# Causal self-attention in 32-row TensorE tiles with reordered groups, and matmuls without a reader in the norms

**Trace summary.** How to read it: one execution, slowest core, us unless ns; L and a number is a source line. 1 busy time by engine, 2 the same in 40 slices (tenths; PEclk the granted TensorE clock), 3 DMA queues, 4 the chain that set the end, 5 groups by cost and what they waited for, 6 DMA issues and landing times. The chain is left out here.

```text
span 1638.1 us, 23901 instructions
## 1 busy us (share of the span) xinstructions
PE 1389.7 (85%) x8983; PEld 895.5 (55%) x8985; DVE 959.1 (59%) x2435; ACT 709.0 (43%) x1484; POOL 201.9 (12%) x196
## 2 busy tenths in 40 slices
PE   5789796889789887996889888997659799996998
PEld 4456453556456453664446544555424577775676
DVE  4567564654667645666467556676454477776333
ACT  2355422232365434554265444554324366664211
POOL 0233000200033011422024020421000000000000
PEclk9899897889899898999899999999869699998999
DMA  3100000110000000000000000000010200000000
GB/s 118 51 9 2 1 1 19 59 59 1 1 20 1 1 18 20 1 1 8 12 20 2 1 18 1 20 1 0 18 54 1 105 1 2 1 1 1 1 1 14
DMA packets 5433, 27.28 MB, mean 17 GB/s; under 512 B 656, under 2 KB 3024, under 8 KB 4560
## 3 DMA queue, kind: packets, MB, share of 16 engines
q1 hardware_dynamic: 5328, 25.79, 4.3%
HBM read 25.26 MB, written 0.52 MB: 16 GB/s over the span
## 5 line engine op out<-in xcount | busy, mean ns | idle before, releaser
L605 DVE TENSOR_REDUCE minus_max<-ps 128x2 f32<-128x256 f32 (+1 forms) x320 | 249.0, 819 | 102.6 <-PE ps L597 102.4
L887 ACT ACTIVATE scratch<-ps 128x512 f32<-128x512 f32 (+1 forms) x480 | 220.1, 538 | 176.3 <-PE ps L810 176.1
L869 POOL TENSOR_TENSOR k_head<-stacks,consts 128x512 f16<-128x512 f16 x140 | 145.0, 1040 | 540.9 <-remote 333.6
L595 PE MATMUL ps<-k_head,stacks 128*128 128x128 f16 (+3 forms) x640 | 163.9, 310 | 15.4 <-POOL k_head L869 11.1
L808 PE MATMUL ps<-stacks,k_head 128*128 128x512 f16 (+3 forms) x640 | 162.1, 308 | 4.7 <-DVE stacks L918 3.9
L1029 PEld LDWEIGHTS ps<-weights,hidden 128*128 128x128 f32 x1216 | 143.6, 192 | 25.6 <-issue 23.4
L1029 PE MATMUL ps<-weights,hidden 128*128 128x128 f32 x1216 | 144.2, 275 | 1.0 <-DVE hidden L1082 1.0
L597 PE MATMUL ps<-masks 128*128 128x128 bf16 x640 | 130.8, 224 | 0.0
L1082 DVE TENSOR_TENSOR hidden<-hidden,ps 128x512 f32<-128x512 f32 x88 | 60.4, 688 | 111.2 <-ACT hidden L1062 111.0
L810 PE MATMUL ps<-masks 128*128 128x128 bf16 x640 | 124.3, 223 | 0.0
L1062 ACT ACTIVATE hidden<-ps 128x512 f32<-128x512 f32 x88 | 52.6, 597 | 151.2 <-PE ps L1008 151.2
(11 more groups left out here) (283 smaller groups left out, 2479.2 us busy)
## 6 DMA issues: line engine op xcount, KB each, us to landing
weights<-in_l3f SPq DMA_DIRECT2D x1, 4184.0 KB, 12.8
weights<-in_l2a SPq DMA_DIRECT2D x5, 707.5 KB, 4.1
weights<-in_l1f SPq DMA_DIRECT2D x1, 3076.0 KB, 10.4
weights<-in_l2b SPq DMA_DIRECT2D x4, 768.5 KB, 4.3
weights<-in_l0f SPq DMA_DIRECT2D x1, 2756.0 KB, 9.5
weights<-in_l3x SPq DMA_DIRECT2D x1, 2126.0 KB, 7.8
weights<-in_l0x SPq DMA_DIRECT2D x1, 2114.0 KB, 10.0
weights<-in_l2f SPq DMA_DIRECT2D x1, 1616.5 KB, 8.0
```

The costliest lines, as they stand in the source:

```text
L595: nc.tensor.matmul(out[:, 0:(i + 1) * P], core.q_stack[:, c, b * S + i * P:b * S + (i + 1) * P], core.k_head[:, (u % 2) * HPC + 2 * pair + ...
L605: return core.nc.vector.tensor_reduce(core.minus_max[:, u % 2, i, first:first + HROWS + 1:HROWS], banks[:, :, 0:(i + 1) * P], AX.X, ALU.ma ...
L869: nc.gpsimd.tensor_tensor(core.k_head[:, (u % 2) * HPC + j, :], core.k_stack[:, c, b * S:(b + 1) * S], core.consts["stack_rows"][:, j:j + ...
L887: nc.scalar.activation(core.head_probs[:, (u % 2) * HPC + j, at:at + w], ps[:, bank, 0:w], ACT.Exp, scale=float(HD) ** -0.5).then_inc(exp_ ...
```

**Old kernel.**

| | before |
|---|---|
| median of 3 runs, us | 1640.5 (1639.19 to 1642.82) |
| profiled execution, us | 1640.09 |
| its span, us | 1638.1 |
| mean granted TensorE clock, share of full | 0.917 |
| TensorE matmul busy, us | 1389.7 (85%) |
| VectorE busy, us | 959.1 (59%) |
| ScalarE busy, us | 709.0 (43%) |
| GpSimd busy, us | 201.9 (12%) |

**Reference program.**

```python
def layernorm(x, w, b):
    mu = jnp.mean(x, axis=-1, keepdims=True)
    var = jnp.var(x, axis=-1, keepdims=True)
    return (x - mu) * jax.lax.rsqrt(var + EPS) * w + b
def rmsnorm(x, w):
    return x * jax.lax.rsqrt(jnp.mean(x * x, axis=-1, keepdims=True) + EPS) * w
# self-attention: 16 heads of 8 features, causal, 512 x 512 scores for each batch and head
def sdpa(q, k, v, bias):
    s = jnp.einsum('bhqd,bhkd->bhqk', q, k) * scale + bias
    p = jax.nn.softmax(s, axis=-1)
    return jnp.einsum('bhqk,bhkd->bhqd', p, v)
for l in range(4):                       # layer 2, N_LAYERS = 4
    h = rmsnorm(x, n1[l])
    q, k, v = jnp.split(h @ Wqkv[l].T + bqkv[l], 3, axis=-1)
    x = x + merge_heads(sdpa(rope(q), rope(k), v, causal_bias)) @ Wo[l].T + bo[l]
    x = x + cross_attention(rmsnorm(x, n2[l]), memory)
    h3 = rmsnorm(x, n3[l])
    x = x + jax.nn.silu(h3 @ Wg[l].T) * (h3 @ Wu[l].T) @ Wd[l].T
```

**Patch.** It replaces the masked copies of k by matmuls with 32 contraction rows, each in its head's own row tile of the array (`tile_position`). The mask of the row scores is added by four small matmuls for each head instead of one; the mask of the scores by key rows is dropped, and GpSimd zeroes the upper triangles of the exponentials (`affine_select`) before the products with v. The row scores run up to two groups ahead of the unit's end, and the 12 score tiles and the turned maxima of a unit go round a ring of three banks. The products with v of a unit go, but for the first part, into the first half of the next unit, the raw turn and the normalisation later in it. In every `norm` without work beside it, and in `rms_add`, TensorE is given matmuls of 512 columns in sets of four (`spin`), whose output nobody reads. Smaller edits keep bank 7 from being read after a spin. In the diff, from `self_attention` on, removed lines are left out as they stand in the listing above.

```diff
+def spin(core, n):
+    left, right = core.pick[:, 0, 0, :], core.pick[:, 1, :, :]
+    for _ in range(n):
+        core.nc.tensor.matmul(core.ps[:, SPIN_BANK, :], left, right, start=True, stop=True)
@@ -252,6 +263,16 @@
         def _(pe):
             if beside is not None:
                 beside.tensor(pe)
+            else:
+                spin(core, 4)
+                for k, half in enumerate(halves):
+                    pe.wait_ge(means_ready, half[-1] + 1)
+                    spin(core, 4)
+                if xt is None:
+                    pe.wait_ge(rstd_ready, len(halves))
+                    spin(core, 4)
+                    pe.wait_ge(scaled_by_vector, len(vectors))
+                    spin(core, 4)
             if xt is not None:
                 for n in range(NT):
                     if n in scalars:
...
             dve.wait_ge(added, 1)
+        @block.tensor
+        def _(pe):
+            spin(core, 4)
+            for n in (NTB, NT):
+                pe.wait_ge(means_ready, n)
+                spin(core, 4)
+            pe.wait_ge(rstd_ready, 1)
+            for n in (NTB, NT):
+                pe.wait_ge(scaled, n)
+                spin(core, 4)
@@ -584,23 +616,38 @@
 UNITS = B * NC
 GROUPS = 2 * NTB
 TILE_ORDER = (0, 3, 2, 1)
+GROUP_PAIRS = (1, 0, 1, 1, 0, 1, 0, 0)
+GROUP_TILES = tuple(TILE_ORDER[GROUP_PAIRS[:g].count(GROUP_PAIRS[g])] for g in range(GROUPS))
+def head_rows(j):
+    return slice(HROWS * j, HROWS * (j + 1))
 def row_scores(core, u, g, banks):
     nc = core.nc
-    b, c, pair, i = u // NC, u % NC, g // NTB, TILE_ORDER[g % NTB]
+    b, c, pair, i = u // NC, u % NC, GROUP_PAIRS[g], GROUP_TILES[g]
     for k in range(2):
-        out = banks[:, k, :]
-        nc.tensor.matmul(out[:, 0:(i + 1) * P], core.q_stack[:, c, b * S + i * P:b * S + (i + 1) * P],
-                         core.k_head[:, (u % 2) * HPC + 2 * pair + k, 0:(i + 1) * P], start=True, stop=False)
-        last = nc.tensor.matmul(out[:, i * P:(i + 1) * P], core.masks[:, 0, :], core.masks[:, 1, :], start=False, stop=True)
+        j = 2 * pair + k
+        nc.tensor.matmul(banks[:, k, 0:(i + 1) * P], core.q_stack[head_rows(j), c, b * S + i * P:b * S + (i + 1) * P],
+                         core.k_stack[head_rows(j), c, b * S:b * S + (i + 1) * P], start=True, stop=False,
+                         tile_position=(HROWS * j, 0))
+    for r in range(P // HROWS):
+        for k in range(2):
+            j = 2 * pair + k
+            last = nc.tensor.matmul(banks[:, k, i * P + HROWS * r:(i + 1) * P], core.row_masks[head_rows(j), 0, r, :],
+                                    core.row_masks[head_rows(j), 1, r, HROWS * r:P], start=False,
+                                    stop=(r == P // HROWS - 1), tile_position=(HROWS * j, 0))
     return last
 def row_maxima(core, u, g, banks):
-    pair, i = g // NTB, TILE_ORDER[g % NTB]
+    pair, i = GROUP_PAIRS[g], GROUP_TILES[g]
     first = ONE_ROW + 2 * pair * HROWS
     return core.nc.vector.tensor_reduce(core.minus_max[:, u % 2, i, first:first + HROWS + 1:HROWS],
@@ -664,16 +711,16 @@
                     nc.tensor.matmul(stack_bank(n), core.pick[:, 2 * i, c, :], core.high[:, i, half], start=True, stop=False)
                     nc.tensor.matmul(stack_bank(n), core.pick[:, 2 * i + 1, c, :], core.low[:, i, half], start=False,
                                      stop=True).then_inc(stacked, 1)
-                    if t >= 2:
-                        g = (t - 2) * NC + c
-                        if g == 0:
-                            pe.wait_ge(keys_masked, HPC)
-                            emptied(pe, 0)
-                        elif g == 1:
-                            pe.wait_ge(low_ready, 4)
-                        else:
-                            pe.wait_ge(max_ready, g - 1)
-                        row_scores(core, 0, g, row_banks(g)).then_inc(rows_ready, 1)
+                    if t >= 2 and c % 2 == 1:
+                        for g in ((t - 2) * NC + c - 1, (t - 2) * NC + c):
+                            if g == 0:
+                                emptied(pe, 0)
+                                emptied(pe, first_key_stack)
+                            elif g == 1:
+                                pe.wait_ge(low_ready, 4)
+                            else:
+                                pe.wait_ge(max_ready, g - 1)
+                            row_scores(core, 0, g, row_banks(g)).then_inc(rows_ready, 1)
@@ -738,10 +785,6 @@
             for n in range(2 * NC):
                 if by_vector(n):
                     evacuate(dve, n)
-            emptied(dve, first_key_stack)
-            for j in range(HPC):
-                nc.vector.tensor_scalar(core.k_head[:, j, :], core.k_stack[:, 0, 0:S], core.consts["stack_rows"][:, j:j + 1],
-                                        None, ALU.mult).then_inc(keys_masked, 1)
             low(3)
@@ -759,13 +802,26 @@
     nc, ps = core.nc, core.ps
-    ident, ident_b = core.consts["ident"], core.masks[:, 0, :]
-    mask_cols = core.masks[:, 2, :]
-    PLACE = {0: (4, 0, 0), 1: (5, 0, S), 3: (5, S - P, 2 * S - P), 2: (6, 0, 2 * S)}
-    PIECES = ((4, (0,), 0, S), (5, (1, 3), S, S), (6, (2,), 2 * S, S // 2))
-    with core.stage() as (block, (keys_masked, rows_ready, max_ready, max_turned, max_added, scores_ready, exp_ready,
+    ident = core.consts["ident"]
+    PLACE = {0: (0, 0), 1: (0, S), 3: (S - P, 2 * S - P), 2: (0, 2 * S)}
+    PIECES = (((0,), 0, S), ((1, 3), S, S), ((2,), 2 * S, S // 2))
+    TILES = len(PIECES) * HPC
+    QUARTERS = 4
+    FIRST_BANK, N_BANKS = 4, 3
+    KEY_TILES = (0, 1, 3, 2)
+    VALUE_PARTS = ((0, 0, S // 2), (0, S // 2, S), (1, P, S), (3, 3 * P, S), (2, 2 * P, S))
...
+    def place_of_tile(n):
+        return n + 1 + min((n + 2) // TILES, UNITS - 1)
+    def place_of_turn(u):
+        return 0 if u == 0 else (TILES + 1) * u - 2
...
+        def group(u, g):
+            return (u - 1) * GROUPS + g
+        def row_banks(n):
+            return ps[:, 2 * (n % 2):2 * (n % 2) + 2, :]
+        def ring_bank(place):
+            return ps[:, FIRST_BANK + place % N_BANKS, :]
+        def early(u, quarter):
+            first = GROUPS * (u + 1) + EARLY_GROUPS + 2 * quarter
+            return [divmod(n, GROUPS) for n in (first, first + 1) if n < GROUPS * UNITS]
         @block.tensor
         def _(pe):
+            def emptied(place):
+                before = place - N_BANKS
+                for u in range(UNITS):
+                    if before == place_of_turn(u):
+                        pe.wait_ge(max_added, u + 1)
+                        return
+                if before >= 0:
+                    pe.wait_ge(exp_ready, before - min((before + 1) // (TILES + 1), UNITS - 1))
             def maxima(u, g):
...
+                n = group(u, g)
                 if n >= 2:
                     pe.wait_ge(max_ready, n - 1)
...
+                row_scores(core, u, g, row_banks(n)).then_inc(rows_ready, 1)
             def turn_maxima(u):
...
+                pe.wait_ge(max_ready, GROUPS * u)
+                emptied(place_of_turn(u))
                 for i in range(NTB):
...
+                    last = nc.tensor.transpose(ring_bank(place_of_turn(u))[:, i * P:(i + 1) * P], core.minus_max[:, u % 2, i, :],
+                                               ident)
                 last.then_inc(max_turned, 1)
...
+            def scores(u, k):
+                b, c, j = u // NC, u % NC, k % HPC
+                n = u * TILES + k
+                if k == 0:
+                    pe.wait_ge(max_added, u + 1)
+                emptied(place_of_tile(n))
+                for kt in PIECES[k // HPC][0]:
+                    col, _ = PLACE[kt]
+                    w = S - kt * P
+                    last = nc.tensor.matmul(ring_bank(place_of_tile(n))[:, col:col + w],
+                                            core.k_stack[head_rows(j), c, b * S + kt * P:b * S + (kt + 1) * P],
+                                            core.q_stack[head_rows(j), c, b * S + kt * P:(b + 1) * S], start=True, stop=True,
+                                            tile_position=(HROWS * j, 0))
+                last.then_inc(scores_ready, 1)
+            def values(u, part):
                 b, c = u // NC, u % NC
...
+                if part == 0 and u >= 1:
+                    pe.wait_ge(attended_ready, u)
+                kt, lo, hi = VALUE_PARTS[part]
+                pe.wait_ge(masked, NTB * u + KEY_TILES.index(kt) + 1)
+                at = PLACE[kt][1] + lo - kt * P
+                for j in range(HPC):
+                    last = nc.tensor.matmul(ps[head_rows(j), 7, lo:hi], core.v_ones[:, b * NTB + kt, HPC * c + j, :],
+                                            core.head_probs[:, (u % 2) * HPC + j, at:at + hi - lo],
+                                            start=(part == 0), stop=(part == len(VALUE_PARTS) - 1),
+                                            tile_position=(0, HROWS * j), skip_group_check=True)
```

(118 more changed lines are left out.)

52 lines of the change are left out of this document (8 added, 44 removed).

**Effect.** Slower: a run takes 2.8% more time than it did.

| | before | after |
|---|---|---|
| median, us | 1640.46 | 1692.88 |
| runs, us | 1639.19 to 1642.82 | 1673.09 to 1704.95 |
| ratio after / before (95% interval) | | 1.0278 (1.0189 to 1.0366) |
| profiled execution / its span, us | 1640.09 / 1638.1 | 1704.95 / 1703.1 |
| mean granted TensorE clock | 0.917 | 0.851 |

The changed kernel is slower, and its runs differ by 32 us where those of before differ by 4.

What follows compares the result with a forecast made beforehand. TensorE was taken to set the pace in self-attention, with VectorE's 7.25 us a unit the floor after the change. Savings of 56 + 30 + 30 = 116 us gave 1525 us, between 1470 and 1590.

Steps and rivals of the forecast that it cites:

- shorter units of self-attention: Self-attention: units fall from 10 us to 8.6 us, 1.4 us less each, 56 us over 40 units.
- sooner starts and the projections: Self-attention starts without waiting for GpSimd's copies, and VectorE's copies in the projections go: 6 us a call, 30 us.
- 30 us from the norms: Unread matmuls keep the clock mostly up in TensorE's gaps: 1.5 us in each of some twenty norms and additions.
- the floor and the stalls: Self-attention unit: VectorE's 7.25 us of work become the lower bound, and stalls bring it to 8.6 us.
- The other side of the prediction: Self-attention masks cost 2.5 us a unit, spins delay turns: 60 us lost against 40 won, 1660 us; slower had chance 0.05.
- A delay of the turns by the unread matmuls: Spins hold up the turns; part of the slower case's 60 us loss, with no size of its own.

**Why the prediction was wrong, and where it was right.**

The prediction was 1525 us, between 1470 and 1590, as a sum of 56 us from shorter units of self-attention, 30 us from its sooner starts and the projections, and 30 us from the norms. The kernel took 1692.88 us in the median, 52 us more than the 1640.46 of before.

**The main cause.** In self-attention the matmuls that make the scores now contract over 32 rows of TensorE's array instead of 128, and for most of the time in which they run the granted clock is 1.2 GHz instead of 2.4. A unit of four heads, from one addition of the maxima on VectorE to the next, takes 8.96 us where the changed kernel has the full clock, 13.86 us where it has half, and took 10.02 us before. The cause was isolated by two kernels in the new order in which no two score matmuls overlap: with 128 rows the clock was 1.00 (units of 11.92 us), with 32 rows, and the small masks, in one tile 0.50 (20.77 us). And with only the score matmuls put into tiles, in the old order and with the old masks, the clock fell too, to means of 0.50 to 0.66 over a unit, and the kernel took 2137.06 us. From the first to the eighth addition of the maxima the five self-attentions took 369.6 us before, 31 of them at half clock, and 422.7 us in the profiled run after, 359 of them at half clock. What follows, up to the next norm, is longer too, 27.0 us against 19.1 in the first inner layer. About 1.5 us of that is the new order, which moves products behind the last addition: with 128-row scores, at full clock, it took 20.5 us.

**The step that failed** is the one that took the full clock for granted: "VectorE's 7.25 us become the floor; with stalls I expect 8.6 us, 1.4 us less, 56 us over 40 units". The window that it read showed 1.00 in self-attention, but with 128-row matmuls, and the prediction carried that clock over to another kind of matmul. It was 0.50 for 359 of the 422.7 us, and a unit took 13.86 us there and not 8.6. Units at half clock are bound by TensorE, busy for 10.00 of 10 us, and VectorE has 5.66 us.

**What was right.** At full clock a unit took 8.96 us against the 8.6 foreseen, so the floor and the stalls were nearly as thought. Of the sooner start a part is there: from the first to the second addition of the maxima it is 8.7 us instead of 13.1 to 14.2, about 5 us in each of five calls against 6 foreseen with the projections. But some of it is work put off to behind the last addition, and before the first addition nothing was won: from the norm it took 24.6 to 24.7 us in the inner layers, where the kernel before with the unread matmuls alone took 23.8 to 23.9. And the unread matmuls in the norms were sized well: put alone into the kernel before they gave 1613.16 against 1640.57 us, 27.4 us where 30 were foreseen. By subtraction the change to self-attention alone costs about 1692.9 - 1613.2 = 80 us, or 60 to 92 over its four runs. The lower clock accounts for more than all of this: with seven intervals of 8.7 + 6 x 8.96 = 62.5 us, which is an estimate from the units at full clock, a self-attention would be 11 us shorter than before up to its last addition and not 10.6 longer, and would lose about 1.5 us of that behind it.

**The other side of the prediction** named the right sign for a wrong reason. It was that 48 more small mask matmuls in a unit cost 2.5 us. With the masks of the row scores made by 16 matmuls of 128 rows instead of 64 of 32, a unit at half clock took 15.51 us instead of 13.86: beside 32-row scores the small ones were the cheaper ones, as they overlap, while a 128-row mask behind 32-row scores came about 0.1 us later than its columns ask for. Only beside 128-row scores did the small ones cost, in units of 11.92 us against 10.02 before, at full clock. A delay of the turns by the unread matmuls, which it also named, was there in one place: in the norm at the top of the layer loop, from its second pass on, twelve of them, issued late, stood 4.9 us in front of the turns, so that in the second pass it took 10.1 us instead of 6.4 from the norm's first statistics to the next matmuls. The other norms more than paid for it.

**What stays open.** What the clock goes by was not found. One unread 128-row matmul of 512 columns before each group of row scores left the clock at 0.50 with TensorE busy without a gap, and the kernel took 1972.28 us. The changed kernel has the full clock back in a part of every self-attention, and no run shows what brings it back; the kernel with all heads in one tile and the one with unread matmuls inside never had it between the first and the last addition of a self-attention. No kernel kept tiles, overlap and full clock together, so that a unit of 8.96 us throughout was seen only in stretches.

**What to carry to other kernels.**

A cheaper kind of matmul can cost the clock that the old kind was granted: before counting on row tiles, run one stretch of them and read the granted clock there, since here it halved while TensorE was busy all the time. Compare unit lengths at the same clock, so that a schedule which is good (8.96 against 10.02 us) and a clock which is lost are not taken for one thing. Two parts of one change should be tried apart: here one gave 27 us and the other took 80.

**What the runs showed of the hardware that was not expected.**

- The busy share in the profile does not tell the granted clock. With 32-row score matmuls TensorE was busy for 10.00 of 10 us at 0.50; with 128-row score matmuls the kernel before had 1.00, also in its cross-attention where TensorE was busy for only 3.63 of 5 us:

```profile
580.00:585.00 5.00, 3.63 (x29) 3.15 (x29) 2.76 (x8) 1.98 (x4) 2.56 (x3) 1.00 0.00 0
```

  The Trainium skill says, in "TensorE: Matmul & The Clock Gate", section "Part 1: The HAM clock gate", that the gate goes by how busy the engine has been. For idle stretches and the norms the runs agree (half clock behind a gap of 3.24 us before, full clock with unread matmuls in it); for 32-row matmuls they do not, if busy means what the profile shows.
- Overlap of row tiles is worth much and is easily lost. At half clock a unit took 13.86 us with four tiles, and 20.77 us with the same matmuls all in one tile.
- A 128-row matmul among 32-row ones cost about 0.1 us more than its columns at half clock; eight unread ones in a unit, 8 x 0.43 = 3.4 us by their columns, made it longer by 7.0 us, 20.87 against 13.86, as each also parts two groups of matmuls that had overlapped.
